# New step orders for a five-stage pipelined kernel, from a new table of offsets

## The edit

The table of offsets gets other values for turns 0, 1, 2 to 6, 7 and 8, so the planner puts the same steps into other orders on every engine. The planner's delay after a placement of queries or keys into the stack (`place`) goes from 4.5 to 5.5 us, which acts only through the planned order. The offsets were found by a search whose own plays of a turn used longer TensorE steps behind an idle time and longer stack transfers; that search is not part of the kernel. In turn 0 VectorE gets two more waits before it writes over memory from which TensorE transposes weights, one before the normalised input and one before its quantisation. The entries of turns 0 and 2 to 6 are shown; those of turns 1, 7 and 8 change in the same way.

```diff
 EARLIER = {
...
-    0: {'P0': 267, 'V0': 170, 'begin0': -114, 'close0': -110, 'dT': 105, 'down': -91, 'exp': -144, 'fci': -97, 'front0': 183, 'gT': 81,
-        'gate': 168, 'keys': 18, 'kv': 272, 'kw': 275, 'lin': 133, 'ln0': -104, 'ln2': 175, 'lo': 45, 'mask0': -126, 'max0': 160,
-        'nw': -63, 'out0': 162, 'parts0': 206, 'sc': 203, 'state': 212, 'tok0': 131, 'u': -9, 'w': -100, 'wT': 189, 'ws': 282,
-        'x0': -143},
...
-    2: {'P0': 80, 'P1': -87, 'V0': 87, 'V1': -93, 'begin0': -68, 'begin1': 87, 'close0': -81, 'close1': -124, 'down': -98, 'exp': 2,
-        'fc': -90, 'front0': -98, 'front1': -80, 'gate': -100, 'keys': -21, 'kv': 79, 'kw': 28, 'lin': 98, 'ln0': -163, 'ln2': -122,
-        'ln3': -126, 'ln4': -26, 'mask0': -91, 'mask1': 52, 'max0': -14, 'max1': -93, 'nw': 20, 'out0': -72, 'out1': -109, 'parts0': 100,
-        'parts1': 76, 'state': -70, 'store': 4, 'tok0': -110, 'tok1': -88, 'u': -14, 'wT': 112, 'ws': 74, 'x0': 16},
...
+    0: {'P0': 180, 'V0': -11, 'begin0': -1, 'close0': -91, 'dT': 123, 'down': 129, 'exp': -127, 'fci': -56, 'front0': 132, 'gT': 91,
+        'gate': 141, 'keys': -122, 'kv': 193, 'kw': 133, 'lin': 113, 'ln0': -59, 'ln2': 12, 'lo': 35, 'mask0': -32, 'max0': 152,
+        'nw': -65, 'out0': 135, 'parts0': 172, 'sc': -84, 'state': -72, 'tok0': 124, 'u': 151, 'w': -79, 'wT': 154, 'ws': -75, 'x0': 162},
...
+    2: {'P0': -58, 'P1': -67, 'V0': -68, 'V1': -71, 'begin0': -56, 'begin1': -41, 'close0': -85, 'close1': -15, 'down': -80, 'exp': -86,
+        'fc': -54, 'front0': -73, 'front1': -63, 'gate': -83, 'keys': -88, 'kv': -85, 'kw': -71, 'lin': 31, 'ln0': -47, 'ln2': -91,
+        'ln3': -60, 'ln4': -88, 'mask0': -142, 'mask1': 48, 'max0': -27, 'max1': 108, 'nw': -70, 'out0': 67, 'out1': -187, 'parts0': -17,
+        'parts1': -64, 'state': -38, 'store': -23, 'tok0': -131, 'tok1': 42, 'u': -27, 'wT': -55, 'ws': -75, 'x0': -90},
...
 }
@@ -219,7 +218,7 @@
                 self.add("ACT", b, ("p2", L, hh, x), 0.6, [("DVE", ("ra", L, hh, x))])
                 self.add("DVE", b, ("rb", L, hh, x), 0.72, [("ACT", ("p2", L, hh, x))], frees=("qk", L, hh, x))
                 last = ("P", 0, 7 + 8 * hh) if L == 1 or 3 not in self.stages else ("P", 1, 15 + 16 * hh)
-                self.add("SP", b, ("place", L, hh, x), 0.7, [("DVE", ("rb", L, hh, x)), ("PE", last)], late=4.5)
+                self.add("SP", b, ("place", L, hh, x), 0.7, [("DVE", ("rb", L, hh, x)), ("PE", last)], late=5.5)
         for c in range(TOKEN_STEPS[L]):
             self.add("PE", t, ("tok", L, c), 1.8, [("ACT", ("hT", L))] + values, 1)
             self.add("ACT", t, ("vals", L, c), (0.42, 0.6)[L], [("PE", ("tok", L, c))], frees=("tok", L, c) if L == 1 else None)
@@ -1696,7 +1695,12 @@
                                 add_residual(key, xC, xB, c)
 
                     def fp4_input():
-                        yield from layernorm("ln2", xA, xn2, 1, lambda c: read_out(now, ("o", 0, c)), None, ("q1", 0))
+                        for step in layernorm("ln2", xA, xn2, 1, lambda c: read_out(now, ("o", 0, c)), None, ("q1", 0)):
+                            yield step
+                            if now.turn.number == 0 and step == ("ln2", LN_STEPS - NC):
+                                dve.wait_ge(*group_filled(now, ("dT", 1)))
+                        if now.turn.number == 0:
+                            dve.wait_ge(*group_filled(now, ("gT", 1, 1)))
                         yield from quantised(("q1",), xn2.rearrange("p c d -> p (c d)"), fa, fb, fc, NC * D, xq_ready)
 
                     def gate():
```

## What the kernel has to compute

```python
# layer 0, attention: 16 heads of 16; softmax over all earlier keys (its column sums give key weights)
# and softmax over the own and the previous segment of 64
out_t   = softmax(scores within two segments) @ v
kv[r]   = sum_s w[r, s] k[s] (x) v[s]        # w: decayed, normed sums of the full softmax
y       = tw * out_t + (1 - tw) * (q @ kv[segment])
# layer 0, MLP: inputs and weights rounded to blocks of 16 FP4 values
h       = silu(fp4(x) @ fp4(w_gate).T) * (fp4(x) @ fp4(w_up).T);  fp4(h) @ fp4(w_down).T
# layer 1, attention with LoRA weights and ALiBi, then an MLP with dequantised integer weights
o       = softmax(q @ k.T / 4 + alibi + causal) @ v
z       = silu(ln(x) @ w1 + b1) @ w2 + b2
```

## The kernel as it stood

| | before |
|---|---|
| median of three runs | 1858.96 us |
| the profiled execution, its own time | 1860.58 us |
| span of its trace | 1858.6 us |
| TensorE busy | 1682.2 us (91%) |
| TensorE weight load busy | 989.5 us (53%) |
| VectorE busy | 1492.0 us (80%) |
| ScalarE busy | 850.1 us (46%) |
| GpSimd busy | 364.3 us (20%) |
| mean granted TensorE clock | 0.956 |

### Profiler output for the unedited kernel

How to read it: one execution, slowest core, us unless ns; L and a number is a source line. 1 busy time by engine, 2 the same in 40 slices (tenths; PEclk the granted TensorE clock), 3 DMA queues, 4 the chain that set the end, 5 groups by cost and what they waited for, 6 DMA issues and landing times. The chain is left out here.

```text
span 1858.6 us, 33929 instructions
## 1 busy us (share of the span) xinstructions
PE 1682.2 (91%) x12272; PEld 989.5 (53%) x12272; DVE 1492.0 (80%) x3952; ACT 850.1 (46%) x2043; POOL 364.3 (20%) x646
## 2 busy tenths in 40 slices
PE   4787887998999999998999989998999989997987
PEld 1354445554575556654575545654565545755634
DVE  6899787978888788978889688878889887786743
ACT  2643282437625365436625276344634366243231
POOL 2151013211122022120222021220221101320020
PEclk9799888998999999998999989999999989999998
DMA  9403305140322312150332202341321402300500
GB/s 198 62 24 61 42 5 79 20 51 13 47 48 35 46 35 34 29 68 13 48 47 36 35 25 36 48 54 28 47 36 33 50 13 36 48 2 0 81 2 12
DMA packets 76260, 75.67 MB, mean 41 GB/s; under 512 B 8575, under 2 KB 74543, under 8 KB 76079
## 3 DMA queue, kind: packets, MB, share of 16 engines
q1 hardware_dynamic: 63422, 60.92, 24.3%
q10 hardware_dynamic: 12672, 12.58, 2.2%
HBM read 17.77 MB, written 4.19 MB: 12 GB/s over the span
## 5 line engine op out<-in xcount | busy, mean ns | idle before, releaser
L863 PE MATMUL ps<-ST 111*128 111x256 bf16 (+7 forms) x1024 | 265.2, 319 | 55.5 <-ACT E L1248 35.3
L1248 ACT ACTIVATE E<-ps,NM 128x256 f32<-128x256 f32 (+3 forms) x512 | 258.7, 514 | 85.1 <-DVE NM L1561 57.8
L1554 DVE TENSOR_REDUCE BM<-ps 128x8 f32<-128x512 f32 (+2 forms) x384 | 228.0, 594 | 29.5 <-PE ps L864 27.2
L1605 DVE TENSOR_REDUCE TM<-ps 128x1 f32<-128x384 f32 (+3 forms) x384 | 210.3, 593 | 43.8 <-PE ps L864 43.1
L1280 ACT ACTIVATE E<-ps 128x1024 f32<-128x1024 f32 (+3 forms) x256 | 170.2, 702 | 143.3 <-PE ps L968 83.2
L1824 POOL TENSOR_SCALAR_AFFINE_SELECT E<-E 128x512 f32<-128x512 f32 x128 | 85.3, 666 | 765.4 <-ACT E L1266 765.4
L1834 POOL TENSOR_SCALAR_AFFINE_SELECT E<-E 128x256 f32<-128x256 f32 x256 | 126.1, 498 | 519.3 <-ACT E L1280 517.7
L864 PE MATMUL ps<-M,idb 128*128 128x128 bf16 x1024 | 209.5, 231 | 0.0
L863 PEld LDWEIGHTS ps<-ST 96*128 96x128 bf16 (+1 forms) x1024 | 104.4, 103 | 185.0 <-ACT E L1248 67.5
L1104 PE MATMUL ps<-WgT,hTB 128*128 128x352 f32 x512 | 164.5, 469 | 0.6 <-ACT hTB L1176 0.5
L1646 DVE RECIPROCAL rd<-ps 128x512 f32<-128x512 f32 x32 | 107.3, 3352 | 37.3 <-PE ps L983 20.8
(11 more groups left out here) (181 smaller groups left out, 3047.1 us busy)
## 6 DMA issues: line engine op xcount, KB each, us to landing
ST<-PT SPq DMA_DIRECT2D x384, 128.0 KB, 6.0
xn_keys<-in_x ACTq DMA_DIRECT2D x8, 512.0 KB, 3.9
xA<-in_x ACTq DMA_DIRECT2D x8, 512.0 KB, 3.8
out<-xC ACTq DMA_DIRECT2D x8, 512.0 KB, 2.9
ST<-MXT SPq DMA_DIRECT2D x192, 4.0 KB
w<-in_fc_q SPq DMA_DIRECT2D x2, 1024.0 KB
Wqkv<-in_wqkvT SPq DMA_DIRECT2D x2, 768.0 KB, 5.2
xB<-in_fc_s SPq DMA_DIRECT2D x2, 512.0 KB, 3.6
```

What stands on the lines that cost most here:

```text
L863: pe.matmul(d, ST[0:K, 0, p, c * P:(c + 1) * P], ST[0:K, 1, p, 0:w], start=True, stop=False)
L1248: ins = act.activation(E[:, i % 4, jj, 0:w], slot(now, key)[:, n * T // 2:n * T // 2 + w], ACT.Exp, bias=NM[:, i % 4, jj:jj + 1], accum_ou ...
L1554: return bm, counted(dve.tensor_reduce(bm, d.rearrange("p a (g n) -> p a g n", n=SEG), X, ALU.max))
L1605: dve.tensor_reduce(TM[:, c, positions], d, X, ALU.max, negate=True).then_inc(frees(now, key), 1)
```

## Expected

TensorE was taken to bound the kernel where all stages run, VectorE turn 0. Gains of 5 us (turns 2 to 6), 3 (turn 0), 2 (turn 1) and 1 (turn 7), about 11 us, gave 1848 us, range 1829 to 1866 us.

## On the chip

The kernel needs nearly the same time, 0.25% more.

The changed kernel takes 1864.88 us (median of 20 runs, 1859.83 to 1868.61) against 1859.35 us before (20 runs, 1856.93 to 1863.51). The ratio is 1.0025 with a 95% interval of 1.0016 to 1.0035: slower by a quarter of a per cent. The profiled execution took 1864.3 us, with a span of 1862.6 us and a mean granted TensorE clock of 0.952.

What follows compares the result with a forecast made beforehand.

Steps and rivals of the forecast that it cites:

- TensorE bounds the middle turns: Turns 2 to 6: TensorE busy for 1022.5 of 1070 us, at a granted clock of 0.97.
- a new order there wins about 1 us in each: Turns 2 to 6: about 1 us of idle and clock won from each, 5 us.
- the largest named wait: Turns 2 to 6: TensorE waits for ScalarE's exponentials, 35.3 us in 65 pieces over the whole span.
- The longer planned delay is nearer to the traces: Placement into the stack: 5.5 us fits better than 4.5, as transfers land a median 6.0 us after issue.
- the 9.1 us in turn 0: Turn 0: a stack wait of 9.1 us that should shrink, most of that turn's 3 us gain.
- Turn 0 wins 3 us: Turn 0, bound by VectorE: 3 us won, mostly the stack wait.
- turn 1 wins 2 us: Turn 1, with 21.6 us of TensorE idle: 2 us won.
- turn 7 wins 1 us: Turn 7, with 17.9 us of TensorE idle: 1 us won.
- The sum: Gains of turns 0, 1, 2 to 6 and 7 together: about 11 us in all.
- The way to the other side: Turns 2 to 6 come out 3 us longer each, giving 1874 us; slower by over 0.3% at 0.25.

## Afterwards

### Why the prediction was wrong in direction

The prediction was 1848 us, faster by 0.6%; the kernel takes 1864.88 us, 0.25% slower. Point by point:

- *TensorE bounds the middle turns, and a new order there wins about 1 us in each.* Nearly right in size: turns 2 to 6 went from 1072.3 to 1065.9 us in the first pair of profiles, 1.3 us a turn, and with their old order alone put back the kernel took 1876.85 us. Half of the mechanism held. TensorE's idle time in them fell from 48.1 to 39.7 us, but no lost clock was won back: its busy time rose by 2.0 us. Nor did the gain come from the largest named wait, the one for ScalarE's exponentials: in these turns it rose from 20.5 to 25.0 us, while the one for VectorE's row weights fell from 8.7 to 3.5 us.
- *The longer planned delay is nearer to the traces, so waits for the stack shrink, such as the 9.1 us in turn 0.* This step failed, in two ways. It took the delay for what decides these waits, but the offsets changed with it, and they moved the work that covered the placement. And it compared the planner's 5.5 us with the 6.0 us from issue to landing of one transfer, where one half's placement is 13 transfers, and the first score that needs them starts 15.4 us after the first issue. The planner counts two steps of 0.7 us and a delay of 5.5 us, 6.9 us in all. TensorE's wait for placements rose from 9.3 to 20.4 us over the span. The one of turn 0 went from 9.1 to 10.0 us, and the delay could not have acted on it: the planner's order of turn 0 is the same at 4.5 and at 5.5 us, with either table. That a longer delay helps these offsets did hold: with 4.5 us put back and the new offsets kept, the wait was 24.5 us and the kernel took 1894.26 us.
- *Turn 0 wins 3 us, turn 1 wins 2 us, turn 7 wins 1 us.* Turn 0 showed -2.5 us and turn 1 -0.95 us, but in five more executions of the same orders turn 0 took 171.6 to 175.0 us and turn 1 202.1 to 204.3 us; beside 173.55 and 203.2 us before, no gain of theirs is established. Turn 7 lost 5.0 us.
- *The sum had no term for turn 8.* The prediction said that a new order can also lose idle time and clock, but the sum added up gains alone, in the turns with most idle time, and left out turn 8 without a reason. Turn 8 lost 11.75 us, nearly twice what the middle turns won.
- *The way to the other side: turns 2 to 6 come out 3 us longer each.* The slower side came true, but by turns 7 and 8, not by the middle ones.

The main cause of the measured outcome is the new order of turn 8, which went from 109.05 to 120.8 us. It moves six of eight steps of the last layer's first product from before the first score to after it. They had covered the placement of queries and keys: before, TensorE waited 0.2 us for it, after, 7.1 us, and another 5.3 us for the rows of maxima that stand behind the second half's placement on the same queue. The idle time costs once more, since the clock falls in it: turn 8's granted clock was 0.90 in place of 0.94, and TensorE's busy time grew by 3.1 us for the same instructions. With turn 8 alone planned as before the kernel took 1855.97 us, at 0.9971 of the time before the change, and turn 8 went to 109.3 us. With the new order kept and half of turn 8's placement transfers left out the kernel took 1854.51 us and turn 8 108.6 us. So, to within the scatter of a microsecond or two, the order loses by the uncovered placement.

The second cause is turn 7, which went from 206.6 to 211.6 us. With turns 7 and 8 both planned as before, the kernel took 1849.71 us, 0.9947 of the time before, and turn 7 206.9 us. That this is close to what had been predicted for the whole change is luck: it lacks the orders that were counted on to win in turn 7, and most of it is what the middle turns won. That turn 7's order costs about 5 us is shown by that run; why, the trace and an estimate say. The trace has 3.3 us of wait for a placement and 3.9 us in place of 0.9 us for VectorE's row weights. Played with a placement delay of 14.0 us in both fixed orders, so that a placement takes 15.4 us in all, the planner gives turn 7 5.4 us more in the new order and turn 8 12.5 us more; at its own price of 5.5 us, and 4.5 us before, it gave turn 7 1.3 us less and turn 8 0.1 us more. This is an estimate, and it isn't right everywhere: for turn 1 it has a loss of 4.1 us that the traces don't show.

### What to carry to other kernels

An order planned with too low a price can leave a transfer uncovered, and the plan doesn't show it: here it gave turn 8 105.1 and 105.2 us, and the traces 109.05 and 120.8 us. So measure a transfer step from its first issue to the start of its consumer, with all transfers of the step and those ahead of it on the queue, not from one transfer's issue to its landing, and play a new order with that price before it is run. No run here has an order that was found with such a price. When a change reorders many stages, give every stage a term, the short ones too: turn 8 lasts 6% of the time and decided the outcome. Where stages are kept apart by barriers, the better order can be taken stage by stage: here the new order for the full turns with the old one for the last two gave 1849.71 us.

### What the runs showed of the hardware

Moving the bytes set the pace of the placement in turn 8 more than issuing the transfers. In full, one half's 13 issues took 8.5 us (a median of 0.607 us for one transfer), and the score that waits for them came 15.4 us after the first. For 5.4 us after the last issue the DMA engines still moved 126 GB/s at a mean share of 1.09. In the kernel before, one of the issues took 1.55 us and all of them 9.5 us, and the score came no later, again after 15.4 us. With half the bytes in as many transfers the issues took 8.7 us and the score came after 13.8 us, but the rate had fallen too, to 73 GB/s at a share of 0.59 behind the last issue. With half the transfers, and so half the bytes, it was 4.7 and 9.5 us, at 118 GB/s. No run changes the number of issues at the same bytes, so this rests on the rates and the share. The Trainium skill, on the page "DMA: Bandwidth & Descriptors", section "Issuing engines are not separate DMA queues", says that the sequencer's time for starting a DMA is usually small relative to the DMA itself; for a single transfer this trace agrees, with 0.607 us beside 5.9 us from issue to landing.

The clock fell within one wait. Busy time and clock of the kernel after in turn 8, in and behind the 7.1 us wait, in slices of 1 us (TensorE, weight load, VectorE, ScalarE, GpSimd, granted clock, DMA share, GB/s):

```profile
1723.00:1724.00 1.00, 0.00 (x0) 0.00 (x0) 0.00 (x0) 0.00 (x0) 0.00 (x0) 1.00 1.13 130
1724.00:1725.00 1.00, 0.00 (x0) 0.00 (x0) 0.00 (x0) 0.00 (x0) 0.00 (x0) 0.82 1.13 129
1725.00:1726.00 1.00, 0.00 (x0) 0.00 (x0) 0.00 (x0) 0.00 (x0) 0.00 (x0) 0.50 1.15 132
...
1731.00:1732.00 1.00, 1.00 (x8) 0.51 (x6) 1.00 (x3) 0.00 (x0) 0.00 (x0) 0.77 0.00 0
```

TensorE went idle at 1721.4 us, the granted clock dropped to 0.50, its level of 1.2 GHz, in the slice from 1724 us, and after the restart at 1728.48 us it was back up within the slice from 1731 us, so the first scores ran at the lower level: the first took 0.61 us, where the same instruction took 0.39 us before. The Trainium skill, on the page "TensorE: Matmul & The Clock Gate", section "Part 1: The HAM clock gate (the "warmup" mystery)", says that the throttled state is the default and activity releases it; this trace agrees, with 0.50 behind the wait and 1.00 ahead of it.

Turn 9, whose order no kernel here changes, took 44.8 to 48.1 us in all profiled executions, after the old and the new order of turn 8 alike. So the -2.2 us that it showed in the first pair of profiles is not established as a gain of the change.
